# Macaron layer: first two LayerNorms emitted ahead of the FFN weight build, and its casts moved from GpSimd to VectorE

### What does this kernel compute?

```python
def _unfold_tt(G1, G2):
    W = jnp.einsum('abcd,cefg->abefdg', G1, G2)
    return W.reshape(OUT_FEATURES, IN_FEATURES)
def _L0_ffn_ref(x, ...):
    W_real = _unfold_tt(G1_R, G2_R)
    W_imag = _unfold_tt(G1_I, G2_I)
    x_real, x_imag = jnp.split(x, 2, axis=-1)
    out_real = x_real @ W_real.T - x_imag @ W_imag.T + bias_real
    out_imag = x_real @ W_imag.T + x_imag @ W_real.T + bias_imag
    return jnp.concatenate([out_real, out_imag], axis=-1)

x = x + 0.5 * _L0_ffn_ref(_layernorm(x), ...)
x = x + _L0_attn_ref(_layernorm(x), ...)
x = x + 0.5 * _L0_ffn_ref(_layernorm(x), ...)
```

### What does the change do?

In the build, the copies and the negated copy of `wb` into `big` are executed by VectorE (`self.dve`) and no longer by GpSimd. The calls of the build move from `build` into `p_ln_ffn`, behind the emission of the LayerNorms of tiles 0 and 1, which are now both emitted before the tile loop; tile 2 and later ones are emitted one tile ahead as before. For the second FFN the barrier that the build waits on is taken after those two LayerNorms are emitted, so it includes them.

```diff
--- before.py
+++ after.py
@@ -276,9 +276,7 @@
 
     def build(self, upto=9):
         self.p0_loads()
-        if MK.SUB < 10 or MK.SUB >= 13:
-            self.p1_ffnw()
-        else:
+        if MK.SUB >= 10 and MK.SUB < 13:
             self.ev_bigw_done = None
         if upto >= 2:
             self.p_ln_ffn(1)
@@ -289,7 +287,6 @@
         if upto >= 5:
             self.p5_delta(upto)
         if upto >= 9:
-            self.p1_ffnw(extra=tuple(self.s.barrier()), reload=True)
             self.p_ln_ffn(2)
         self.p9_out()
         self.p_debug()
@@ -379,10 +376,10 @@
                 for dst, sc in dsts:
                     ov = dst.rearrange("p (b e) -> p b e", b=32)
                     if sc == 1.0:
-                        ev_cp = self.pool(lambda e, ov=ov, src=src: e.tensor_copy(
+                        ev_cp = self.dve(lambda e, ov=ov, src=src: e.tensor_copy(
                             ov, src), deps=ev_in)
                     else:
-                        ev_cp = self.pool(
+                        ev_cp = self.dve(
                             lambda e, ov=ov, src=src: e.tensor_scalar_mul(ov, src, -1.0),
                             deps=ev_in)
                 self.ev_bigw.append(ev_cp)
@@ -437,10 +434,17 @@
             return self._emit_ln(i, par, extra)
 
         ap_pend = {0: emit_tile_ln(0)} if nt else {}
+        if nt > 1:
+            ap_pend[1] = emit_tile_ln(1)
+        if MK.SUB < 10 or MK.SUB >= 13:
+            if which == 1:
+                self.p1_ffnw()
+            else:
+                self.p1_ffnw(extra=tuple(s.barrier()), reload=True)
         for i in range(nt):
             par = i % 2
             ev_ap = ap_pend.pop(i)
-            if i + 1 < nt:
+            if i + 1 < nt and i + 1 not in ap_pend:
                 ap_pend[i + 1] = emit_tile_ln(i + 1)
             if sub < 2:
                 continue
```

### Where does the old version spend its time?

One profiled execution on the slowest core, in us unless ns is written; L12 is line 12 of the kernel. 1 busy time (PEld: TensorE's weight loads), 2 busy tenths in 40 slices (PEclk: granted clock), 3 DMA queues, 4 the chain that ended last, 5 costly groups with the idle time before them and its releaser, 6 DMA issues.

```text
span 4075.7 us, 35649 instructions; the slowest of 8 cores (4052.3 to 4075.7 us)
## 1 busy us (share of the span) xinstructions
PE 1248.3 (31%) x12112; PEld 619.7 (15%) x12112; DVE 1382.4 (34%) x2767; ACT 402.0 (10%) x1129; POOL 238.1 (6%) x314
## 2 busy tenths in 40 slices
PE   0553323311233333103333321034333211333254
PEld 0121001111221111102120111022111111221011
DVE  1222214455421244563122445532134554321121
ACT  0225100011000001100000011000000110000121
POOL 4000000000100000001000000100000001000300
PEclk9775555655555555555555555555556555555576
DMA  4002112201812221019212210411222009112102
GB/s 128 0 0 52 33 28 26 26 8 11 19 27 36 47 30 19 8 9 19 41 27 46 31 15 8 25 17 26 42 41 26 12 8 24 22 31 47 26 0 83
DMA packets 284802, 114.94 MB, mean 28 GB/s; under 512 B 203280, under 2 KB 260768, under 8 KB 284608
## 3 DMA queue, kind: packets, MB, share of 16 engines
q0 software_dynamic: 139504, 70.91, 18.6%
q1 hardware_dynamic: 112224, 32.70, 3.4%
q10 hardware_dynamic: 32896, 9.05, 1.1%
HBM read 147.46 MB, written 26.08 MB: 43 GB/s over the span
## 4 chain that ended last, share of the span: by engine, by line
PE 29%; DVE 25%; DMA 22%; issue 12%; ACT 6%; POOL 2%; ACTq 2%; DVEq 1%; SPq 1%; POOLq 0%
PE pp L251 29%; DMA wring<-woT 8%; DMA wring<-wqT 2%; DMA wring<-wkT 2%; DMA wring<-wvT 2%; DVE subtmp L945 2%; DMA scr_tc<-tcst 1%; DMA lgT<-scr_flat 1%; ACTq L274 1%; ACT cacc L656 1%; DVE cacc L952 1%; ACT xTt L455 1%; DVE cacc L659 1%; DVE cacc L665 1%; DVE cacc L662 1%
## 5 line engine op out<-in xcount | busy, mean ns | idle before, releaser
L251 PE MATMUL pp<-x2s,wring 128*128 128x512 bf16 x768 | 340.0, 623 | 579.8 <-DMA wring<-wqT 109.7
L251 PE MATMUL pp<-wring,oT 128*128 128x512 bf16 x256 | 119.4, 621 | 387.2 <-DMA wring<-woT 387.2
L251 PEld LDWEIGHTS pp<-x2s,wring 128*128 128x128 bf16 x768 | 99.7, 139 | 819.6 <-issue 819.6
L647 DVE COPY rawt<-pp 128x512 f32<-128x512 f32 x96 | 66.3, 691 | 404.2 <-PE pp L251 404.2
L251 PE MATMUL pp<-ci,xln 128*128 128x128 bf16 x384 | 79.1, 257 | 343.9 <-ACT xTt L455 168.3
L1222 DVE TENSOR_TENSOR R<-R,pp 128x512 f32<-128x512 f32 x32 | 20.6, 685 | 475.2 <-PE pp L251 475.2
L656 ACT ACTIVATE cacc<-rawt,cconvb,cconvw 128x512 f32<-128x512 f32 x96 | 78.0, 813 | 1048.5 <-DVE rawt L647 1039.0
L251 PE MATMUL pp<-big,xTt 128*128 128x512 bf16 x512 | 166.5, 485 | 20.0 <-ACT xTt L455 20.0
L251 PE MATMUL pp<-stripB,stripA 16*16 16x16 bf16 x2048 | 54.0, 167 | 358.4 <-DMA stripB<-scr_t16t 308.8
L1171 ACT ACTIVATE Sb<-Sm 128x512 bf16<-128x512 f32 x32 | 20.1, 629 | 1356.3 <-DVE Sm L1168 1356.3
L479 DVE SCALAR_TENSOR_TENSOR R<-pp,R 128x512 f32<-128x512 f32 x64 | 44.3, 692 | 301.3 <-PE pp L251 301.3
(11 more groups left out here) (155 smaller groups left out, 2478.3 us busy)
## 6 DMA issues: line engine op xcount, KB each, us to landing
wring<-woT POOLq DMA_DIRECT2D x64, 512.0 KB, 5.2
x2s<-scr_x2t SPq DMA_DIRECT2D x8, 1024.0 KB, 6.9
wring<-wqT POOLq DMA_DIRECT2D x16, 512.0 KB, 5.7
wring<-wkT POOLq DMA_DIRECT2D x16, 512.0 KB, 5.6
wring<-wvT POOLq DMA_DIRECT2D x16, 512.0 KB, 5.6
out<-R SPq DMA_DIRECT2D x16, 512.0 KB, 6.9
R<-x ACTq DMA_DIRECT2D x8, 512.0 KB, 12.2
R<-x POOLq DMA_DIRECT2D x8, 512.0 KB, 9.5
```

The costliest lines, as they stand in the source:

```text
L251: return e.matmul(out, lhsT, rhs, start=start, stop=stop, tile_position=tp)
L647: e_raw = self.dve(lambda e, pb=pb: e.tensor_copy(self.rawt[:, 3:3 + 512], pb[:, 0:512]), deps=(ev_last,))
```

### How long did it take before?

| | before |
|---|---|
| kernel time, median of 3 | 4076.26 us (4076.02 to 4078.44) |
| the profiled execution's own time | 4077.31 us |
| its span on the slowest core | 4075.7 us (cores: 4052.3 to 4075.7) |
| PE busy | 1248.3 us, 31% |
| DVE busy | 1382.4 us, 34% |
| ACT busy | 402.0 us, 10% |
| POOL busy | 238.1 us, 6% |
| chain that ended last | PE 29%, DVE 25%, DMA 22%, issue 12%, ACT 6%, POOL 2% |

### What was expected?

The serial chain of loads and casts building the FFN weight was taken to count in full at both FFN heads. Casts 19, first FFN 2 and second FFN 3 sum to 24 us gained, thus 4052 us, range 4042 to 4063.

### What happened to the run time?

The kernel now needs 0.75% less time.

The changed kernel takes 4045.54 us, median of 10 runs (4041.1 to 4055.14); the kernel before, timed beside it, takes 4076.14 us, median of 10. The ratio is 0.9925, with a 95% interval of 0.9913 to 0.9937: 30.6 us less, between 26 and 35 us by the interval.

A forecast was written before the change was run, and what follows sets the result against it.

The forecast's parts named there:

- all the signs: Both FFN heads: casts shorter on VectorE, late starts costing time, net gains of 2 us (first FFN) and 3 us (second).
- The mis-sized term: Casts of both weight builds: moving 16 per build to VectorE takes 9.5 us off each build, 19 us for both.
- The first FFN, forecast net 2 us gained: First FFN head: 3.8 us of LayerNorm and transposes run during the build, against 2 us for late x.
- The second FFN, forecast net 3 us gained: Second FFN head: 11.6 us behind the last cast go, against 8.7 us of barrier and LayerNorms put ahead of the build.
- The way to the other side: Both builds: slow strided VectorE casts cancel the gain, late starts cost 16 us against 15 saved; about 4086 us; slower 0.02.

### Why was the prediction right, and which of its terms were too small?

The prediction was 4052 us, 24 us less than before, in a range of 4042 to 4063 us; measured were 4045.54 us, 30.6 us less. The direction, the mechanism and all the signs held: casts shortened on VectorE, late starts of both builds, and more than these saved behind them. Each term came out larger than it was put. One premise was too strict: that no matmul of the stage runs until the build is complete. In the changed kernel the first weight matmul began 0.8 to 1.3 us before the last cast ended, in both FFNs and on all cores.

**The main cause is the duration of the casts.** In both weight builds a round is a strict chain: eight loads into one buffer, two casts out of it, then the next loads. Moving the 16 casts of a build from GpSimd to VectorE shortened the stretch from first to last cast from 50.3 to 37.5 us in the first FFN and from 48.8 to 36.6 us in the second, 25 of the 32.7 us by which the two heads (the stretches from the start of an FFN stage to the first addition to `R`) shrank on the mean core. The move alone, in the old order, shortened the same stretches by 12.7 and 12.0 us. With every cast done twice on VectorE they went back to 48.8 and 48.7 us, and the kernel took 0.9987 of the time of before, against 0.9989 with the new order and the casts on GpSimd. The two agree for a good reason: eight rounds with a span of 2.49 us of doubled casts make 19.9 us, and GpSimd's eight pairs of a build made 19.8 us. Against the change, 22 us more of casts in both builds cost about 25 us of time. So a microsecond of cast costs about a microsecond of time, whichever engine makes it. Freeing GpSimd as an issuer of loads was worth nothing that these runs show: the waits for loads between the casts of a build add up to 28.9 us in both of these kernels.

**The mis-sized term.** The prediction took 9.5 us off each build for the casts, from the low end of its own estimate of 9 to 13 us (0.45 to 0.7 us a cast). The duration was inside the estimate, 0.59 us. But two casts in a row overlap on VectorE: a pair spans 1.09 us, not 1.18, thus 8.7 us a build against 19.8 us on GpSimd, 11.1 us off. The stretches shrank by 12.8 and 12.2 us, and the rest lies in the waits for loads between the casts. In the first build it comes from two cores of the kernel before, where this stretch took 55 and 56 us against 48 to 49 us on the six others. In the second the seven waits fell from 29.0 to 27.9 us; why they did stays open.

**The negating cast.** It took 1.92 us on GpSimd and 0.59 us on VectorE, a ratio of 3.3, against 1.8 for the plain cast. Four of 16 casts gave 5.4 of the 11.0 us of busy time that the second build saved (7.7 us to 2.3, and 20.0 to 9.0 in all). The Trainium skill, in "GPSIMD Engine Reference", section 4.1 "Engine selection", sends elementwise work to VectorE but calls GpSimd "roughly line-rate" with one input. That row names add, multiply and maximum and not a cast; read for the casts as well, it would have the move gain next to nothing. The measurement decides against it for this strided fp32 source with bf16 output.

**The first FFN, forecast net 2 us gained.** The signs held and the sizes did not. LayerNorm ahead of the copies delayed the first copy by 7.1 us, not 2, since VectorE waited for the first tile of `x` until 23 to 25 us and had nothing to normalize before. GpSimd issued that tile's load at 5.1 us, behind its other loads, and it landed at 24.9 us on the slowest core; the second tile, issued by ScalarE, had landed at 6.6 us. Loading the first tile from ScalarE as well was not tried. But 5.6 us of that were made up by the first cast: in the kernel before, the matmul pair that waits for the first store of `wb` (the first products of the factors, on their way to DRAM) started 10.1 us after the copies, in the changed one 5.35 us after. The gain is in that first store. On the mean core it was issued at 25.4 us and took 8.9 us to land in the kernel before, while loads of `x` kept landing until 35.9 us; in the changed kernel it was issued at 32.4 us, the last load of `x` landed at 34.4 us, and it took 3.4 us. With the casts moved alone it took 8.3 us, with the order changed alone 3.5 us, so the casts have no part in it. That the loads of `x` are what slowed it is read from these times; it was not tried by itself. Behind the build 4.8 us were saved, where 3.8 were forecast. The prediction called these 3.8 us LayerNorm and transposes; by the trace of the kernel before, the LayerNorm of tile 0 was over before the last cast ended, and what stood behind it were the transposes. Net 3.4 us.

**The second FFN, forecast net 3 us gained.** 8.5 us of delay (8.7 forecast) against 12.5 us saved behind the last cast (11.6 forecast), and 0.3 us between: net 4.3 us. The saving is larger than the distance to the first weight matmul, because the matmuls whose weights are complete now run under the last casts. The delay comes from the barrier, not from the work: with the second build waiting on the barrier taken before the LayerNorms, the first copy came 7.6 us after the last attention addition and no longer 15.4 us, and the head was 7.7 us shorter still.

**What the prediction did not see.** First, the two halves are not independent. With the casts moved and the order kept, the first head gave 7.5 us back: VectorE executes in order, so the statistics of tile 0, which ran under the build while GpSimd did the casts, waited behind all 16 of them, and behind the last cast 15.4 us passed and not 7.9. That kernel gained about 19 us (ratio 0.9954), the order with the casts left on GpSimd about 4 (0.9989, interval up to 1.0), and both together 30.6. In the heads, where it is measured more sharply, the halves give 19.0 and 8.7 us, the whole 32.7. The part of the order that emits the LayerNorm first is what lets the casts on VectorE pay in full.

Second, ScalarE too works in the order of emission, and it issues loads of the build. In the kernel before it began the LayerNorm of tile 0 only behind its last load (98.15 us, though the statistics were there since 49 us). In the changed kernel the LayerNorms are ahead of the build, but the copies of the transposes out of PSUM still stand behind the last load: on the mean core the first came 0.1 us after that load was issued, and the first weight matmul 0.25 us after the eighth. So the transposes did not simply vanish under the build, as the prediction has it; they fill its last round. Whether loads issued by other engines alone would start the matmuls earlier was not tried.

**The way to the other side** needed a strided cast of well over a microsecond on VectorE; it took 0.59 us.

### What carries over to other kernels?

In a chain of load, cast, load through one buffer, the duration of the cast counts in full however idle the engine looks over the whole span: count it by rounds, with the span of a back-to-back pair rather than twice the duration of one. Before moving work to another engine, look at what stands behind it in that engine's program, and emit ahead of it what the next stage needs. When work is hoisted in front of a barrier, take the barrier first if it only protects older data: here a barrier that swept in two LayerNorms made the second head 7.7 us longer by the trace, though the times of the two kernels are not clear of each other. And an engine that also issues loads starts its other work only when its last load has been issued: look at where its loads stand.

### What did the runs show of the hardware?

- The same fp32 to bf16 copy of 128x512 elements, read with a stride of 32 elements, took 1039 ns on GpSimd and 590 ns on VectorE (means of 12 in the second build); with a multiplication by -1 it took 1918 ns on GpSimd and 587 ns on VectorE, where it cost nothing extra. A copy of the same size from a contiguous source took 427 ns on VectorE.
- Two independent casts in a row on VectorE spanned 1.09 us, 0.09 us less than twice the duration of one; with a semaphore wait between each cast and its repetition, four spanned 2.49 us, or 0.62 us each. On GpSimd a pair of plain casts spanned 2.02 us.
- A 512 KB store from SBUF to DRAM on the queue of SyncE took 7.9 to 10.0 us from issue to landing when it was issued 9 to 12 us before the last of the 512 KB loads of `x` landed (kernel before, eight cores), and 2.6 to 4.5 us when it was issued at most 3.3 us before that (changed kernel).
- The four small loads of the factors (8 and 2 KB), issued by GpSimd at the start, took 19.9 to 20.9 us to land on the slowest core, and in the changed kernel 19.5 to 20.6 us; at the head of the second build they landed within 2.1 us. What makes the first ones late was not tried.
